# Filler matmuls of 1.8 times the length in TensorE's gaps, in a four-layer transformer kernel on eight cores

**Trace summary.** How to read it: one execution, slowest core, us unless ns; L and a number is a source line. 1 busy time by engine, 2 the same in 40 slices (tenths; PEclk the granted TensorE clock), 3 DMA queues, 4 the chain that set the end, 5 groups by cost and what they waited for, 6 DMA issues and landing times.

```text
span 289.2 us, 8117 instructions; the slowest of 8 cores (286.7 to 289.2 us)
## 1 busy us (share of the span) xinstructions
PE 261.1 (90%) x2912; PEld 181.6 (63%) x2912; DVE 213.6 (74%) x867; ACT 199.3 (69%) x556; POOL 89.7 (31%) x140
## 2 busy tenths in 40 slices
PE   7789899999999999999988999866999999878775
PEld 3257575656757678786776776344779856634432
DVE  4959779978955346577999967999989989344341
ACT  5474846779899979979979864698563587506543
POOL 4100149410201544014547455747651000000100
PEclk9999979999999997999999879779999999999999
DMA  6999000000000000000000000000000000000000
GB/s 143 306 350 349 21 1 3 2 4 1 2 4 4 3 2 0 3 2 2 3 2 2 2 2 3 0 2 0 2 1 2 2 0 2 5 0 2 0 1 11
DMA packets 3032, 9.05 MB, mean 31 GB/s; under 512 B 739, under 2 KB 1968, under 8 KB 2608
## 3 DMA queue, kind: packets, MB, share of 16 engines
q1 hardware_dynamic: 2760, 8.48, 9.2%
q10 hardware_dynamic: 232, 0.05, 0.1%
HBM read 8.41 MB, written 0.07 MB: 29 GB/s over the span
## 4 chain that ended last, share of the span: by engine, by line
PE 61%; DVE 18%; ACT 12%; issue 6%; POOL 2%; DMA 1%; DVEq 0%; ACTq 0%
PE bank L1362 17%; PE outputs L1658 5%; PE bank L1378 4%; PE bank L1606 4%; PE bank L1475 4%; ACT PQ_others L1011 3%; PE outputs L1673 3%; PE bank L1500 3%; DVE mmax L1277 2%; ACT L894 2%; PE bank L1568 2%; PE bank L1414 2%; PE bank L1555 2%; ACT PT L912 2%; PE bank L1515 2%
## 5 line engine op out<-in xcount | busy, mean ns | idle before, releaser
L810 POOL TENSOR_TENSOR rstd<-veps,half_neg 128x1 f32<-128x1 f32 x27 | 15.2, 561 | 128.6 <-DVE veps L1079 128.5
L1277 DVE TENSOR_REDUCE mmax<-bank 128x1 f32<-128x512 f32 x64 | 40.6, 684 | 5.3 <-PE bank L1475 4.8
L910 ACT ACTIVATE PT<-bank 128x512 f32<-128x512 f32 x64 | 34.9, 602 | 9.1 <-PE bank L1606 8.7
L1011 ACT ACTIVATE PQ<-bank,shift 128x77 f32<-128x77 f32 (+2 forms) x96 | 28.7, 424 | 14.1 <-DVE shift L1284 11.9
L1011 ACT ACTIVATE PQ_others<-bank,shift 128x77 f32<-128x77 f32 (+1 forms) x144 | 33.3, 344 | 4.1 <-PE bank L1362 1.8
L1284 DVE TENSOR_REDUCE shift<-bank 128x4 f32<-128x308 f32 (+2 forms) x56 | 26.6, 514 | 8.1 <-PE bank L1515 4.9
L1169 DVE COPY PT<-bank 77x512 f32<-77x512 f32 (+2 forms) x32 | 21.4, 681 | 9.1 <-PE bank L1362 9.1
L1378 PE MATMUL bank<-spread_out 128*128 128x512 bf16 (+3 forms) x92 | 24.6, 357 | 2.8 <-ACT PQ_others L1011 2.0
L912 ACT ACTIVATE PT<-bank 77x512 f32<-77x512 f32 (+2 forms) x40 | 23.1, 606 | 4.3 <-PE bank L1362 3.5
L1362 PE MATMUL bank<-ident,PQ_others 128*77 128x128 f32 (+1 forms) x144 | 23.2, 302 | 2.7 <-ACT PQ_others L1011 2.6
L1606 PE MATMUL bank<-QS,KS 99*128 99x256 bf16 x128 | 20.5, 273 | 1.8 <-DVE ctxT L1335 1.3
(11 more groups left out here) (165 smaller groups left out, 596.5 us busy)
## 6 DMA issues: line engine op xcount, KB each, us to landing
W<-in_w SPq DMA_DIRECT2D x1, 1920.0 KB, 23.3
ada_then_heads<-in_ada SPq DMA_DIRECT2D x1, 1664.0 KB, 10.5
Wg<-in_raw SPq DMA_DIRECT2D x1, 1088.0 KB, 16.4
rows<-in_row SPq DMA_DIRECT2D x1, 896.0 KB, 13.7
context_then_hidden<-in_wc SPq DMA_DIRECT2D x1, 512.0 KB, 12.0
rope<-in_rope SPq DMA_DIRECT2D x1, 512.0 KB, 18.1
vrows<-in_vrow SPq DMA_DIRECT2D x1, 448.0 KB, 11.2
W<-in_w SPq DMA_DIRECT2D x1, 384.0 KB, 17.4
```

The costliest lines, as they stand in the source:

```text
L910: act.activation(to, frm, ACT.Exp, scale=SCALE).then_inc(ready_by_scalar.sem, 1)
L1011: ins = act.activation(unturned(b, n)[:, k], src[:, k], ACT.Exp, bias=shift[:, b, n % slots, i:i + 1], scale=1.0 if s == TOPK16 else -1.0)
L1277: dve.tensor_reduce(mmax[:, b, t, h:h + 1], src[:, :], AX, ALU.max).then_inc(empty, 1)
```

**Starting point.**

| | value |
|---|---|
| time, median of 3 runs | 292.22 us (290.36 to 292.87) |
| profiled execution: its time | 291.01 us |
| profiled execution: span of the slowest core | 289.2 us |
| spans of the 8 cores | 286.7 to 289.2 us |
| mean granted TensorE clock of the 8 cores | 0.964 to 0.980 |
| TensorE matmuls (PE), busy | 261.1 us, 90% of the span |
| VectorE (DVE), busy | 213.6 us, 74% |
| ScalarE (ACT), busy | 199.3 us, 69% |
| GpSimd (POOL), busy | 89.7 us, 31% |
| fills of line 1378 on `spread_out`, busy | 24.6 us in 92 matmuls |
| chain of work that ended last, by engine | PE 61%, DVE 18%, ACT 12%, issue 6% |

**Task.**

```python
x = _L0(x, cond, ctx)   # adaLN; self attention over 512 tokens; cross attention over 77; MLP with gelu
x = _L1(x, cond, ctx)   # adaLN; window attention (64, shifted 32); cross attention on the 16 largest
                        # scores of a row; MLP silu(a) * b
x = _L2(x, cond, ctx)   # adaLN; masked self attention with rotary positions; cross attention; MLP
x = _L3(x, ctx, cond)   # adaLN of both sides; cross attention; projection; x_q + out

# inside each layer:
h = _ln(x) * (1 + scale) + shift
a = softmax(q @ k.T / sqrt(8)) @ v
x = x + gate * (a @ W_o + b_o)
x = x + gate_m * (act(h2 @ W_up + b_up) @ W_down + b_down)
```

**Modification.** Each digit of `FILL_DIGITS` is multiplied by 1.8 and rounded, at most 35 (`z`), the largest digit. The digits add up to 283 units of 128 columns before and to 498 after. The fills of the first pieces (`FIRST_FILL`), the order of the pieces, the banks and all waits stay.

```diff
 FILL_DIGITS = [
     "000000000000000000000000000000000000000000000000000000000000000000000000000000000000000000000000",
-    "000000000000100000000000000000000000000000000000000000000000000000000000000000000000000000000000",
-    "00004020000000040000000000000000000000000000000000000000000000000000000000020060000b000000000000",
-    "000000000000000000000000000000000010000l7000000b000000005200000013000000000007000000001000700201",
-    "000001090000000000000000000000000000000086l55000f330186l50000m55000f330185",
+    "000000000000200000000000000000000000000000000000000000000000000000000000000000000000000000000000",
+    "000070400000000700000000000000000000000000000000000000000000000000000000000400b0000k000000000000",
+    "000000000000000000000000000000000020000zd000000k00000000940000002500000000000d000000002000d00402",
+    "0000020g00000000000000000000000000000000ebz99000r5502ebz90000z99000r5502e9",
 ]
```

**After the run.** Change in run time: +0.4%.

The changed kernel takes 292.90 us (median of 20 runs) against 292.03 us (median of 20 runs, those shown further up among them): ratio 1.004, 95% interval 1.0021 to 1.0058, about 1.2 us. The ratio leaves out executions in a slower state, with a lower clock on some cores, into which both kernels fall at times, so it is not the quotient of the two medians. The forecast was 3.5 us. Its profiled execution took 293.15 us, and the slowest core's span was 291.4 us.

What follows compares the result with a forecast made beforehand. TensorE, VectorE and ScalarE were taken to set the pace in turns. Losses of 2.2 us in the tail, 0.4, 0.8 and 0.8 us earlier made 4.2, less about 0.7 for the clock: 3.5 us, so 295.7 us, range 292.5 to 299.5.

Steps and rivals of the forecast that it cites:

- 215 units of 0.053 us, 11.5 us of extra matmuls: Whole kernel: fills rise from 283 to 498 units of 128 columns, adding 11.5 us of TensorE work at full clock.
- The last 37 us lose 2.2 us: Tail: 127 added units, 6.8 us, partly fit idle times of 0.24, 0.99, 0.23 and 0.38 us; the remainder costs 2.2 us.
- Fills on the chain of waits cost their full length: Tail: fill ahead of output projection costs 0.27 us twice and 0.21 once; small ones between transposes 0.53 together.
- From 200 to 252 us 1.2 us are lost: TensorE nearly full from 230 to 252 us, 0.4 us; half of some 34 units shows from 200 to 230, 0.8 us.
- From 140 to 200 us 0.8 us are lost, and a clock that falls less often gives 0.7 us back: Partly low clock makes units cost up to twice, but TensorE has idle time: 0.8 us lost; steadier clock returns about 0.7.
- The strongest way to the other side: Longer fills hold full clock from 140 to 200 us, shortening TensorE's chains some 4 us: 290.5 us; faster by over 1%: 0.06.

**Why the prediction was too high.**

The prediction had the kernel slower by 3.5 us (295.7 us, range 292.5 to 299.5); it became slower by 1.2 us (292.90 us, ratio 1.004). The direction holds, and 292.90 us lies just inside the range, but the slowdown is a third of the forecast and for the most part not where it was forecast.

**The main cause of the measured slowdown is three fills between 178 and 195 us, 29 of the 215 added units.** With them put back, and the other 186 units kept, the kernel took 0.9975 of the time before [0.9948, 1.0002]. The one whose cost is best traced stands ahead of the MLP of layer 1 for one stream and grew from 11 to 20 units; alone it gave 1.0031 [1.0005, 1.0058]. TensorE waits 2.04 us for this piece's bank, and the fill comes behind that wait, when the matmuls after it could already start: in the kernel before they start 1.21 us after the fill does, after the change 2.11 us, both with the fill at the low clock. The distance between two VectorE instructions at about 190 and 210 us of the span grows by only 0.2 to 0.4 us by this where the clock stays full behind 198 us. Where a low stretch falls on twelve transposes that the other engines wait for, they take 2.84 instead of 1.69 us (granted clock 0.59 instead of 1.00 from 196 to 200 us on one core), and the distance grows by 1.2 to 1.6 us. In the changed kernel that is so on four cores of eight; two more lose 1.4 us with the clock low under the fill and the MLP. The mean of the eight cores went from 20.24 to 21.26 us there; with the three fills put back it was 20.50 us.

**The longer fill at 191 us also brings such a low stretch about.** With it lengthened alone, all six cores whose clock fell at the fill and was back at full within 4 us had another low stretch on the transposes; with the old fill it was two of twelve such cores. On two cores whose low stretches up to the fill agree within 0.1 us, the distance was 20.12 us with 11 units and 21.16 us with 20.

Step by step:

- *215 units of 0.053 us, 11.5 us of extra matmuls.* Right: TensorE's fills were busy for 12.1 us more, and a fill of 35 units holds up what follows for 1.90 us, 0.054 us a unit.
- *The last 37 us lose 2.2 us.* This step failed. From the first reciprocal of this tail to the last update of X it is 34.08 us before and 34.12 us after; with the tail's fills alone lengthened it is 34.14 us. The step went wrong in two ways. First, it took the idle time in TensorE's timeline for the room behind a fill. That time is counted from the modelled end of the last fill matmul. Start to start, two 512-column fill matmuls are 0.216 us apart, but a record of one is 0.379 us long, so each fill is over for the next matmul about 0.16 us before the row says. With the tail's fills at three times their length the matmuls behind them started at the fill's start plus its columns (1.30 us for 24 units), 0.16 us before the record's end. The Trainium skill ("TensorE: Matmul & The Clock Gate", section "Single matmul latency") gives (398 + N) / 2.4 ns for one matmul at full clock, 379 ns for N = 512; the records here have this length, but their ends are modelled. The Trainium skill, same page, section "Back-to-back issue gap", gives N / 2.4 + 2.5 ns, 216 ns, as the gap of isolated matmuls, and 131 ns for a stream with weight loads. Here the fills load weights each time and start 0.216 us apart, and the measurement decides. The room behind the fill of 15 units was 0.56 and not 0.38 us, and it grew by 0.64.
- *Fills on the chain of waits cost their full length (1.3 of those 2.2 us).* Wrong as well, and the second way. The chain names whatever ended last by those modelled ends. After the change it gives 6% of the span to the fills' line instead of 4%, and the tail is 0.04 us longer. The fill ahead of the output projection had 0.19 us of real room; it overran that by 0.08 us, and even this does not show: from the start of the multiplication by the reciprocal to that of the update of X it is 1.56 us before and 1.55 us after. The weights of the projection begin to load 0.07 us before the fill is over, which may be what hides it.
- *From 200 to 252 us 1.2 us are lost.* Not seen from 210 us on: VectorE's distance from 210 to 248 us is the same within 0.05 us on all cores before and after. And without the three fills the rest of the change costs nothing that shows.
- *From 140 to 200 us 0.8 us are lost, and a clock that falls less often gives 0.7 us back.* The costly fills do lie in this part, but by luck: the sum of 0.1 us was too small for the 1.2 us measured, and the reason was another. It is not overrun spread over many fills but three fills and the low clock behind them. Over the timed executions the mean clock rose from 0.970 to 0.973 and the mean span of a core by 0.5 us only, while the slowest core, which sets the time, took 1.2 us more: the spread between cores grew from a standard deviation of 1.6 to 2.1 us.
- *The strongest way to the other side: longer fills hold the clock up and the kernel takes 290.5 us.* As a whole it did not happen, but with the three fills out of it the kernel stands at 0.9975, about 0.7 us less, with a higher mean clock (0.974) than the changed kernel's (0.973) and the old one's (0.970). The interval just reaches 1, so a gain is not shown.

What stays open: how the other two fills, at 181 us, cost. In the changed kernel they seem to weigh at least as much as the one at 191 us: with that one put back alone the mean span stayed (288.46 us against 288.30), with all three put back it fell to 287.05 us. Lengthened alone they gave 1.0016 [0.9997, 1.0035] and a mean span 1.0 us longer, with the mean clock at 0.963 instead of 0.970. But in the trace of that kernel the stretch from 190 to 210 us is unchanged on five of eight cores, so where they cost is not shown. Nor is it shown why the clock falls where it does; the low stretches lie elsewhere on each core of one execution, before the change too. The Trainium skill ("TensorE: Matmul & The Clock Gate", section "What's actually happening") says that the hardware's watch on activity runs freely and does not restart with a kernel, so that the point of change varies; the trace agrees, as the clock first rises to full 4.2 to 7.4 us after the first instruction on the eight cores that run the changed kernel.

**What to carry to other kernels.**

Count the room behind a matmul from its start plus its columns (here 0.054 us for 128) to the start of what follows, not from the end of its record, and don't take a filler's place on a chain of waits for its cost: compare the distance between two instructions of another engine instead. A filler is free where it runs inside a wait, and costs where the wait lies ahead of it, as a wait for its own bank does; look at what the filler itself waits for, and at what releases the matmul behind it. A filler of another length also moves the stretches in which the clock is low, so compare cores whose clock ran alike up to it. Where cores run alike but their clocks fall at different places, the slowest core sets the time, so a change can raise the mean clock and still lose.

**What the runs showed of the hardware.**

- 512-column bf16 matmuls with a weight load each run 0.216 us apart (one fill of 35 units holds up the next matmul for 1.90 us), and a weight load is hidden beside the matmul before it. Twice the distance at the low clock: the records of six matmuls, 21 units, span 2.42 us instead of 1.30.
- Eight cores that run the same program in one execution differ by 6.8 us in span (284.6 to 291.4 us), nearly in the order of the granted clock: the three at 0.988 are the fastest, the two at 0.959 the slowest.
- The clock can fall at another place when one fill ahead of it changes: with 20 units instead of 11 at 191 us, six of six cores with a short low stretch at the fill had another behind 197 us, against two of twelve.
- In the kernel before, two of eight cores had a low stretch of the clock at about 257 us, which made the tail's distance from the first reciprocal to the last update of X 34.6 instead of 34.1 us. None of the 32 profiled cores with the tail's fills at 1.8 times showed one there, but neither did 16 cores of two other kernels with the tail as before, so that the fills prevent it isn't shown.
